# Expert stage of a one-core tower: experts summed in one bank with tokens on the free dimension

## The diff under test

The second product now keeps its weights stationary, split into high and low parts, and streams 512 tokens in float32r. The sum over the experts stays in one PSUM bank for each pair. For this the route of each token must multiply the hidden activations. A matmul with a selector of ones spreads one expert's row of routes over 128 partitions, ScalarE copies it to SBUF, and VectorE forms (hidden + bias) times route. ScalarE rectifies this into the high part. VectorE forms the low part of half 1, and GpSimd that of half 0. The output bias is one matmul for each pair, and the finished sum is turned back by four transposes. The diff, cut to its core:

```diff
         @block.gpsimd
+            def pair(i, p, has_next):
+                for e in range(E):
+                    unit = i * E + e
+                    if e == 2 and has_next:
+                        take_routes(i + 1, 1 - p)          # three copies of 128x32
+                    own = scaled[e % 2][0][:, :]
+                    gp.wait_ge(hidden_hi_made, count)
+                    gp.tensor_scalar(own, own, 0.0, None, ALU.max).then_inc(clipped, 1)
+                    gp.wait_ge(clipped, unit + 1)
+                    gp.tensor_tensor(hidden_lo[e % 2][0][:, :], own, hidden_hi[e % 2][0][:, :].bitcast(F32),
+                                     ALU.subtract).then_inc(lo_made[0], 1)

         @block.tensor
+            def spread_route(i, e, p):
...
+                pe.matmul(spread_ps[:, :], selector[:, e, :], routeT[p][:, :], start=True, stop=True)\
+                  .then_inc(spread_run, 1)
-            def second(i, e, tiles):
+            def second(i, e, p, f):
                 unit = i * E + e
-                for t in tiles:
-                    for f in range(FS):
-                        last = pe.matmul(y_ps[e % 2][:, t * P:(t + 1) * P],
-                                         hidden[e % 2][f][:, t * P:(t + 1) * P], w2_sb[:, e, f, :],
-                                         start=(f == 0), stop=(f == FS - 1))
+                pe.wait_ge(lo_made[f], unit + 1)
+                bank, hi, lo = y_ps[p][:, :], hidden_hi[e % 2][f][:, :], hidden_lo[e % 2][f][:, :]
+                pe.matmul(bank, w2_hi[:, e, f, :], hi, start=False, stop=False)
+                pe.matmul(bank, w2_hi[:, e, f, :], lo, start=False, stop=False)
+                last = pe.matmul(bank, w2_lo[:, e, f, :], hi, start=False, stop=(e == E - 1 and f == 0))
...
+            def pair(i, p, has_next):
                 for e in range(E):
                     first(i, e, p, 0)
+                    first(i, e, p, 1)
+                    if e < E - 1:
+                        spread_route(i, e + 1, p)
+                    elif has_next:
+                        spread_route(i + 1, 0, 1 - p)
                     if before:
-                        second(*before, [0, 1])
-                    first(i, e, p, 1)
+                        second(*before, 1)
+                        second(*before, 0)
                     if e == 0:
-                        start(i, p)
-                    if before:
-                        second(*before, [2, 3])
+                        biases(i, p)                       # one matmul of 512 columns
+                    if e == 2 and at_least(i, 1):
+                        turn_out(i - 1, 1 - p)             # four transposes
+                    if e == 5 and has_next:
+                        turn_routes(i + 1, 1 - p)          # four transposes

         @block.scalar
+            def take_spread(unit, p, reused):
+                act.wait_ge(spread_run, unit + 1)
...
+                act.activation(spread[p][:, :], spread_ps[:, :], ACT.Copy).then_inc(spread_made, 1)
+            def pair(i, p, has_next):
                 for e in range(E):
                     for f in range(FS):
-                        act.wait_ge(hidden_run, unit * 2 + (f + 1))
-                        act.activation(hidden[e % 2][f][:, :], hidden_ps[e % 2][f][:, :], ACT.Relu,
-                                       bias=b1_col[:, e * FS + f:e * FS + f + 1]).then_inc(hidden_out, 1)
+                        if f == 1 and (e < E - 1 or has_next):
+                            take_spread(unit + 1, (e + 1) % 2, at_least(i, 1) or e >= 1)
+                        act.wait_ge(scaled_made, unit * FS + (f + 1))
+                        act.activation(hidden_hi[e % 2][f][:, :], scaled[e % 2][f][:, :], ACT.Relu)\
+                           .then_inc(hidden_hi_made, 1)
+                    if e == 2 and at_least(i, 1):
+                        take_out(i - 1, 1 - p)
+                    if e == 4 and has_next:
                         split(i + 1, 1 - p)
+                    if e == 5 and has_next:
+                        take_routes(i + 1, 1 - p)

         @block.vector
+            def pair(i, p, has_next):
                 for e in range(E):
-                    dve.wait_ge(y_run, unit + 1)
-                    for t in range(T):
-                        dve.scalar_tensor_tensor(
-                            out=total[p][:, t, :], in0=y_ps[e % 2][:, t * P:(t + 1) * P],
-                            scalar=route_by_tile(i, t, e, p), in1=total[p][:, t, :],
-                            op0=ALU.mult, op1=ALU.add).then_inc(y_added, 1)
+                    for f in range(FS):
+                        dve.wait_ge(hidden_run, unit * FS + (f + 1))
+                        if f == 0:
+                            dve.wait_ge(spread_made, unit + 1)
+                        dve.scalar_tensor_tensor(out=scaled[e % 2][f][:, :], in0=hidden_ps[e % 2][f][:, :],
+                                                 scalar=b1_col[:, col:col + 1], in1=spread[e % 2][:, :],
+                                                 op0=ALU.add, op1=ALU.mult).then_inc(scaled_made, 1)
+                    if e == 1 and at_least(i, 1):
+                        add_h(i - 1, 1 - p)
+                    if e == 4 and has_next:
+                        split(i + 1, 1 - p)                # waits for ScalarE's x_hi of the next pair
+                    if e == 5 and has_next:
+                        route_lo(i + 1, 1 - p)             # waits for ScalarE's routeT of the next pair
+                    dve.wait_ge(hidden_hi_made, unit * FS + FS)
+                    dve.scalar_tensor_tensor(out=hidden_lo[e % 2][1][:, :], in0=scaled[e % 2][1][:, :], scalar=0.0,
+                                             in1=hidden_hi[e % 2][1][:, :].bitcast(F32), op0=ALU.max,
+                                             op1=ALU.subtract).then_inc(lo_made[1], 1)
```

More of the change, by code:

```diff
@@ L1695, in experts_stage @@
     PAIRS = hT.shape[1] // PAIR
-    assert FS == 2 and T * E <= P
+    ROWS = (0, 32, 64)
+    assert FS == 2 and E <= 32 and PAIRS % 2 == 0 and PAIRS >= 6
     out_v = out.rearrange("(i t p) d -> i p t d", t=T, p=P)
@@ L1699, in experts_stage @@
         pool = Pools(nc, ctx, "exp")
-        w1_raw, b1_rows, w2_sb = weights.w1, weights.b1_rows, weights.w2
+        w1_raw, b1_rows, w2_raw = weights.w1, weights.b1_rows, weights.w2
         w1_hi = pool.sbuf("w1_hi", [P, E, F2], F32R)
         w1_lo = pool.sbuf("w1_lo", [P, E, F2], F32R)
+        w2_hi = pool.sbuf("w2_hi", [P, E, FS, P], F32R)
+        w2_lo = pool.sbuf("w2_lo", [P, E, FS, P], F32R)
         b1_col = pool.sbuf("b1_col", [P, E * FS])
-        b2_tiles = pool.sbuf("b2_tiles", [P, T, P])
+        b2_raw = pool.sbuf("b2_raw", [P, P])
+        b2_rows = pool.sbuf("b2_rows", [P, P], F32R)
+        ones = pool.sbuf("ones", [P, P])
+        selector = pool.sbuf("selector", [P, E, P], F32R)
         x_hi = [pool.sbuf(f"x_hi{p}", [P, PAIR], F32R) for p in range(2)]
         x_lo = [pool.sbuf(f"x_lo{p}", [P, PAIR], F32R) for p in range(2)]
[L1708 to L1711, removed]
+        route_cols = [pool.sbuf(f"route_cols{p}", [P, T, P]) for p in range(2)]
+        routeT = [pool.sbuf(f"routeT{p}", [P, PAIR], F32R) for p in range(2)]
+        spread = [pool.sbuf(f"spread{p}", [P, PAIR]) for p in range(2)]
+        scaled = [[pool.sbuf(f"scaled{p}{f}", [P, PAIR]) for f in range(FS)] for p in range(2)]
+        hidden_hi = [[pool.sbuf(f"hidden_hi{p}{f}", [P, PAIR], F32R) for f in range(FS)] for p in range(2)]
+        hidden_lo = [[pool.sbuf(f"hidden_lo{p}{f}", [P, PAIR], F32R) for f in range(FS)] for p in range(2)]
+        totalT = [pool.sbuf(f"totalT{p}", [P, PAIR]) for p in range(2)]
         total = [pool.sbuf(f"total{p}", [P, T, P]) for p in range(2)]
@@ L1714, in experts_stage @@
         y_ps = [pool.bank(f"y{p}") for p in range(2)]
-        start_ps = pool.bank("start")
-        route_ps = pool.bank("route")
+        spread_ps = pool.bank("spread")
+        turn_ps = pool.bank("turn")
         zeroed = pool.sem("zeroed")
@@ L1724, in experts_stage, with run_rounds, at_least @@
         x_lo_made = pool.sem("x_lo_made")
-        now_made = pool.sem("now_made")
+        cols_made = pool.sem("cols_made")
         route_turned = pool.sem("route_turned")
-        routeT_made = pool.sem("routeT_made")
-        started = pool.sem("started")
-        start_out = pool.sem("start_out")
+        route_hi_made = pool.sem("route_hi_made")
+        route_lo_made = pool.sem("route_lo_made")
+        spread_run = pool.sem("spread_run")
+        spread_made = pool.sem("spread_made")
         hidden_run = pool.sem("hidden_run")
-        hidden_out = pool.sem("hidden_out")
+        scaled_made = pool.sem("scaled_made")
+        hidden_hi_made = pool.sem("hidden_hi_made")
+        clipped = pool.sem("clipped")
+        lo_made = [pool.sem(f"lo{f}_made") for f in range(FS)]
         y_run = pool.sem("y_run")
-        y_added = pool.sem("y_added")
+        added = pool.sem("added")
```

(197 more changed lines are left out.)

29 lines of the change are left out of this document (12 added, 17 removed).

## The program it belongs to

```python
def _L0_ffn_ref(x, gate_w, gate_b, w1, b1, w2, b2):
    B, S, H, E, K = (8, 1024, 128, 8, 2)
    logits = jnp.einsum('bsh,he->bse', x, gate_w) + gate_b
    topk_vals, topk_idx = jax.lax.top_k(logits, K)
    topk_weights = jax.nn.softmax(topk_vals, axis=-1)
    mask = jax.nn.one_hot(topk_idx, E, dtype=topk_weights.dtype)
    weights = jnp.einsum('bske,bsk->bse', mask, topk_weights)
    h = jax.nn.relu(jnp.einsum('bsh,ehf->bsef', x, w1) + b1)      # w1: (8, 128, 256)
    expert_out = jnp.einsum('bsef,efh->bseh', h, w2) + b2         # w2: (8, 256, 128)
    return jnp.einsum('bseh,bse->bsh', expert_out, weights)
...
h = h + _L0_ffn_ref(_layernorm(h, axis=-1), ...)
```

## Where the time went without the edit

| What | Value |
|---|---|
| median of three executions | 3544.22 us (3544.05 to 3545.24) |
| profiled execution, span | 3540.8 us |
| TensorE busy over the span | 3345.5 us, 94% |
| first expert matmul (L1807) starts | 3098.35 us |
| 3200 to 3300 us: TensorE, VectorE, ScalarE, GpSimd busy | 100.00, 37.43, 42.83, 3.07 us |
| granted TensorE clock, 3200 to 3300 us | 1.00 of full |
| last store issued | 3538.03 us |

### One profiled run, no edit

One profiled execution on the slowest core, in us unless ns is written; L12 is line 12 of the kernel. 1 busy time (PEld: TensorE's weight loads), 2 busy tenths in 40 slices (PEclk: granted clock), 3 DMA queues, 4 the chain that ended last, 5 costly groups with the idle time before them and its releaser, 6 DMA issues. The chain is left out here.

```text
span 3540.8 us, 72476 instructions
## 1 busy us (share of the span) xinstructions
PE 3345.5 (94%) x19816; PEld 2577.9 (73%) x19816; DVE 2523.1 (71%) x7831; ACT 2035.8 (57%) x6319; POOL 1467.6 (41%) x2586
## 2 busy tenths in 40 slices
PE   6999999999999999999999999999999757799999
PEld 4777777777777777777777777777777322399998
DVE  5777777887887878777877887778887556633333
ACT  3666666666666666666666666666665533344443
POOL 4556556444444445444444444444444223000000
PEclk9999999999999999999999999999999979899999
DMA  1000000000000000000000000000000000000000
GB/s 50 8 6 6 6 6 6 1 19 1 0 0 0 1 0 1 20 1 0 0 1 0 0 1 1 0 0 0 0 0 1 3 0 7 18 7 12 9 9 12
DMA packets 23028, 19.31 MB, mean 5 GB/s; under 512 B 3769, under 2 KB 19761, under 8 KB 22833
## 3 DMA queue, kind: packets, MB, share of 16 engines
q1 hardware_dynamic: 20784, 13.10, 1.3%
q0 software_dynamic: 2048, 4.20, 0.7%
HBM read 13.09 MB, written 4.19 MB: 5 GB/s over the span
## 5 line engine op out<-in xcount | busy, mean ns | idle before, releaser
L450 POOL TENSOR_SCALAR lay_probs<-lay_probs,lay_inverse 128x256 f32<-128x256 f32 (+1 forms) x2048 | 924.3, 468 | 1103.9 <-DVE lay_inverse L718 1103.9
L902 ACT ACTIVATE lay_probs<-lay_probs,lay_least 128x256 f32<-128x256 f32 (+1 forms) x2048 | 905.4, 443 | 278.2 <-DVE lay_least L710 278.0
L710 DVE CUSTOM_DVE_ANT_0 lay_probs<-lay_ps_score,lay_mask 128x256 f32<-128x256 f32 (+1 forms) x2048 | 608.8, 352 | 304.8 <-PE lay_ps_score L507 258.5
L507 PEld LDWEIGHTS lay_ps_score<-lay_K,lay_Q 128*128 128x128 f32 x4096 | 696.6, 191 | 103.1 <-issue 3.4
L507 PE MATMUL lay_ps_score<-lay_K,lay_Q 128*128 128x256 f32 (+1 forms) x4096 | 755.7, 328 | 3.3 <-issue 2.0
L422 POOL TENSOR_TENSOR lay_O_lo<-lay_O,lay_O_hi 128x512 fp32r<-128x512 f32 x256 | 349.2, 1364 | 191.8 <-ACT lay_O_hi L924 186.5
L723 DVE COPY lay_probsT<-lay_ps_turn 128x512 f32<-128x512 f32 x512 | 352.9, 689 | 95.8 <-PE lay_ps_turn L533 82.1
L680 DVE TENSOR_SCALAR lay_K<-lay_ps_piece,lay_bias_qkv 64x512 f32<-64x512 f32 x512 | 382.4, 747 | 8.0 <-PE lay_ps_piece L475 4.2
L902 ACT ACTIVATION_READ_ACCUMULATOR lay_probs<-lay_probs,lay_least 128x1 f32 x2048 | 382.8, 187 | 0.0
L888 ACT ACTIVATE lay_Q<-lay_ps_piece,lay_bias_qkv 128x512 f32<-128x512 f32 x256 | 174.5, 682 | 329.8 <-PE lay_ps_piece L475 329.7
L1903 DVE SCALAR_TENSOR_TENSOR exp_total<-exp_ps_y,exp_route_now,exp_total 128x128 f32<-128x128 f32 x512 | 144.1, 344 | 271.9 <-PE exp_ps_y L1819 271.9
(11 more groups left out here) (291 smaller groups left out, 6387.7 us busy)
## 6 DMA issues: line engine op xcount, KB each, us to landing
out<-exp_total SPq DMA_DIRECT2D x16, 256.0 KB, 2.3
first_raw<-in_L_tok_W SPq DMA_DIRECT2D x8, 256.0 KB, 4.3
first_raw_q<-in_L_tok_Wq SPq DMA_DIRECT2D x4, 256.0 KB, 2.7
first_raw_k<-in_L_tok_Wk SPq DMA_DIRECT2D x4, 256.0 KB, 2.9
first_raw_v<-in_L_tok_Wv SPq DMA_DIRECT2D x4, 256.0 KB, 3.6
first_raw_o<-in_L_tok_Wo SPq DMA_DIRECT2D x4, 256.0 KB, 4.4
all_expert_w<-in_L_ffn_w SPq DMA_DIRECT2D x1, 1024.0 KB, 5.3
all_expert_w<-in_L_ffn_w SPq DMA_DIRECT2D x8, 128.0 KB, 4.6
```

The costliest lines, as they stand in the source:

```text
L450: gp.tensor_scalar(probs[k % 2][:, a:b], probs[k % 2][:, a:b], inverse[k % 2][:, q:q + 1], 1.0, ALU.mult, ALU.mult)\
L507: last = pe.matmul(score_ps[bank][:, h * width:(h + 1) * width], Q[:, j, first:first + P], K[h][:, j, s:s + width], start=True, stop=True)
L710: dve.tensor_tensor_reduce(out=probs[k % 2][:, a:b], in0=bank[:, own:own + width], in1=mask[:, 2 * P - width:2 * P], scale=SCALE, scalar=3 ...
L902: act.activation(own, own, ACT.Exp, bias=least[k % 2][:, q:q + 1], scale=-1.0, accum_out=sums[k % 2][:, q:q + 1]).then_inc(exped, 1)
```

## Forecast, written ahead of the run

The prediction took a VectorE and ScalarE ring of 3.2 us per unit, above TensorE's 3.05 us, as the bound; with two stalls, about 11 us more in the loop plus 6 us for setup and output gave 3561 us (3535 to 3588).

## On the chip

The edit cost 1.2% of the run time.

The changed kernel takes 3589.56 us (3587.25 to 3590.75, four runs), against 3544.73 us for the kernel before in the same session (four runs as well). The ratio is 1.0124, with a 95% interval of 1.0110 to 1.0139: 45 us slower.

The account below looks back on a forecast made before the run.

Parts of the forecast that it names:

- TensorE alone would need 25.4 us per pair and gain about 30 us: Changed loop: TensorE's 13 matmuls of 512 columns per unit, near 3.05 us, give 25.4 us per pair if never waiting.
- A ring of VectorE and ScalarE closes once per unit at 3.1 to 3.3 us: Each unit: scaling, high part, copied spread, other high part and low part follow in turn, say 3.2 us with handovers.
- Experts 4 and 5 each stall for about 1.25 us more: VectorE, before its low part, waits for a later ScalarE pass, then does its own: 0.6 + 0.65 us, twice per pair.
- GpSimd's two passes fit inside a unit: In each unit, GpSimd's two passes for half 0's low part were claimed to fit, with no time added.
- The sum itself: Loop total: 8 x 3.2 + 2.5 = 28.1 us per pair, about 11 us more than before over 16 pairs.
- Setup and end add 6 us: Outside the loop: the longer setup and the turned last output add an estimated 6 us.
- VectorE and ScalarE overlap enough that the stalls vanish into TensorE's slack (3521 us): Ring falls under TensorE's work, 25.4 us per pair, about 3521 us; chance of faster by over 0.2%: 0.17.

## Afterwards

### Why the prediction was right in its direction and too low in its size

The main cause of the 45 us is the order of VectorE's work at experts 4 and 5. There it makes a low part for the next pair that waits for ScalarE's fourth pass of the unit, ahead of the low part that TensorE waits for. With these two VectorE passes moved one expert later, and nothing else touched, the kernel took 3537.8 us where the changed kernel took 3589.6 us and the kernel before 3543.1 to 3544.7 us. Under half of these 51.8 us is the wait itself: where VectorE made all low parts and GpSimd none, the same move gained 23.6 us (3550.8 to 3527.2 us). The other 28.2 us need GpSimd's passes too. The wait pushes VectorE's low part into GpSimd's subtraction, and the 30 low parts that this stretched in the changed kernel took 25.4 us more than their 0.69 us each.

- *TensorE alone would need 25.4 us per pair and gain about 30 us.* This nearly bore out. With the two passes later and GpSimd's two passes taken over by VectorE, a pair took 25.7 us, 0.23 us for each of its 113 matmuls, and the kernel took 3527.2 us, 15.9 us less than before. In its profiled run the stretch from the first hidden matmul on was 24.4 us shorter than before (418.1 against 442.5 us), and the setup 7.7 us longer. The gain of the new layout is real, and in the changed kernel it is hidden. (The forecast's upper bound of 3.3 us for 13 matmuls of 0.26 us should read 3.4 us; nothing hangs on it.)
- *A ring of VectorE and ScalarE closes once per unit at 3.1 to 3.3 us.* It was there, at 3.06 us, just under its lower edge. It was not the costly part: with the two passes moved, a ring shorter by half a microsecond changed nothing (3537.7 against 3537.8 us).
- *Experts 4 and 5 each stall for about 1.25 us more.* The wait was rightly foreseen, and this is the step that failed, by size. The forecast of 4.45 us for such a unit was nearly met where GpSimd made no low parts (4.3 and 4.4 us), but the changed kernel took 5.4 and 5.0 us. The stall pushes VectorE's two-input low part, 0.69 us by itself, into the time of GpSimd's two-input subtraction. It then takes 1.76 and 1.31 us, and ends 0.55 us after GpSimd's. Against the forecast that is 5.4 + 5.0 - 2 x 4.45 = 1.5 us per pair, or 22 us over 15 pairs, of the 28.6 us that the forecast of 3561 us fell short.
- *GpSimd's two passes fit inside a unit.* This is the term behind it, put at nothing and with no row for it. By length they did fit: 1.49 us for the clip and 1.30 us for the subtraction, 2.87 us from the start of one to the end of the other in a unit of 3.06 us. But they were not free. Handing them to VectorE, with nothing else touched, took the kernel from 3589.6 to 3550.8 us, 38.8 us. About 25 us of it are the stretched low parts of experts 4 and 5, and about 12 us the other six units, which took 19.5 us in the changed kernel, 19.2 us in the forecast and 18.7 us in that run. With the passes for the next pair one expert later the same handing over still gained 10.6 us.
- *The sum itself.* By its own terms (28.1 against 27.3 us per pair, less 2.5 us at the end) the loop loses 10.3 us and not 11 us. The run without GpSimd's passes, which keeps the two stalls, took 3550.8 us against the forecast 3561 us, and 27.4 us per pair against 28.1 us. So the terms that had a price were about 10 us too high together, and this covered part of the term that had none.
- *Setup and end add 6 us.* The setup alone added 7.1 us. Eight small VectorE passes for the selector stood beside GpSimd's split of the second weights (4.54 us), and one of them took 4.52 us where the median took 0.33 us. The part of the profiled run ahead of the stage was 2.0 us shorter.
- *VectorE and ScalarE overlap enough that the stalls vanish into TensorE's slack (3521 us).* This did not happen. ScalarE's back-to-back starts did hide about 0.1 us each, but VectorE takes up a new unit only after the stalled low part, and no unit behind a stall was shorter than 3.06 us.

The Trainium skill (SBUF — State Buffer, section "Who interferes with whom") states that a VectorE instruction with two SBUF inputs contends with a GpSimd instruction that reads SBUF, and that issue order decides who blocks. The traces agree for GpSimd's subtraction. At expert 4 it began 0.04 us after the start of a two-input VectorE pass and took 1.78 us instead of 1.30 us, and VectorE's next two-input pass then took 1.76 us. VectorE's scaling pass reads one of its inputs from PSUM, and all 256 of them took 0.73 to 0.75 us, most of them overlapping a subtraction. For the clip the traces agree in part. With the passes for the next pair later, a clip that began 0.26 us into a two-input VectorE pass took 1.77 us instead of 1.49 us. In the kernel in which ScalarE also copied the spread route behind both high parts, the 15 low parts that began in the first 0.4 us of a clip of ordinary length took 0.75 to 0.93 us. All ended 1.15 to 1.16 us after the clip's start, however early they began. But a low part that began later ran undisturbed: in the changed kernel 101 two-input passes began 0.56 us or more into a clip, most of them at about 0.9 us, and each took 0.69 to 0.70 us. So a clip that had begun first held VectorE up only to about 0.5 us after its start (1.15 - 0.69, an estimate from these figures). Spans on GpSimd are rough.

### What to carry to other kernels

When an engine works in order, look at each place where it does something for the next round ahead of something that this round waits for, and ask which pass of the other engine it waits on and how far back in that engine's row this pass stands. Give such a pass one step of distance: here one expert's delay for two passes was worth 52 us. A stall also moves passes in time, so list what runs beside the moved pass, and above all two-input passes of VectorE and GpSimd. A term that fits by length can still cost: GpSimd's two passes cost 39 us with the stalls in place and 11 us without them.

### What the runs showed of the hardware

- A two-input VectorE pass of 128x512 took 0.69 us alone and up to 1.76 us beside a GpSimd subtraction that had begun earlier. In all 30 cases of the changed kernel it ended 0.54 to 0.55 us after GpSimd's.
- A GpSimd clip of 128x512 in float32 delayed a two-input VectorE pass that began in its first 0.4 us, by up to 0.24 us (0.93 instead of 0.69 us). It left one that began after 0.56 us or more alone (101 of 101 at 0.69 to 0.70 us).
- A clip of 128x512 in float32 took 1.49 us on GpSimd, longer than its two-input subtraction of the same size (1.27 to 1.30 us). VectorE did clip and subtraction in one pass of 0.69 us.
- TensorE's busy share hid a difference of 3%: 99.2% and 100% busy stood for 425 and 439 matmuls in the same 100 us, and for pairs of 26.5 and 25.7 us.
